# Ternary quantisation by rows on VectorE, and head outputs by quadrants of TensorE

**Profile.** One profiled execution on the slowest core, in us unless ns is written; L12 is line 12 of the kernel. 1 busy time (PEld: TensorE's weight loads), 2 busy tenths in 40 slices (PEclk: granted clock), 3 DMA queues, 4 the chain that ended last, 5 costly groups with the idle time before them and its releaser, 6 DMA issues. The chain is left out here.

```text
span 555.9 us, 12028 instructions; the slowest of 8 cores (551.0 to 555.9 us)
## 1 busy us (share of the span) xinstructions
PE 478.4 (86%) x4906; PEld 379.2 (68%) x4906; DVE 409.8 (74%) x860; ACT 293.0 (53%) x485; POOL 183.3 (33%) x140
## 2 busy tenths in 40 slices
PE   3969768999975977979899989778999979997997
PEld 3757656998854853446788867666788867775785
DVE  4498797668596968787966486786967699778663
ACT  2424334456583765826657454454587454554543
POOL 0226201373774403310222113332234321263553
PEclk9988878999997988999999999999999999999999
DMA  8600004100000000003000000405300000000000
GB/s 214 218 2 1 1 2 121 57 1 0 2 1 1 2 2 0 1 1 86 1 3 2 3 1 1 133 2 155 91 2 2 1 3 2 2 1 1 0 20 19
DMA packets 6932, 16.10 MB, mean 29 GB/s; under 512 B 1823, under 2 KB 3295, under 8 KB 6622
## 3 DMA queue, kind: packets, MB, share of 16 engines
q1 hardware_dynamic: 6878, 15.34, 9.2%
HBM read 14.81 MB, written 0.52 MB: 28 GB/s over the span
## 5 line engine op out<-in xcount | busy, mean ns | idle before, releaser
L1109 POOL TENSOR_TENSOR probL<-probL,invL 128x1024 f32<-128x1024 f32 x16 | 30.4, 1902 | 133.3 <-DVE invL L1404 133.3
L2298 POOL TENSOR_TENSOR h_loM<-hM,h_hiM 126x512 fp32r<-126x512 f32 x28 | 36.3, 1296 | 45.0 <-ACT h_hiM L2423 45.0
L1351 ACT ACTIVATE projL<-bank 128x512 f32<-128x512 f32 x64 | 37.9, 598 | 18.9 <-PE bank L1154 9.6
L1245 PE MATMUL bank<-probTL,valuesL 64*64 64x64 f32 x1024 | 36.7, 222 | 0.2
L1245 PEld LDWEIGHTS bank<-probTL,valuesL 64*64 64x64 f32 x1024 | 32.9, 134 | 5.3 <-issue 1.1
L2038 PEld LDWEIGHTS bank<-w2T,hM 128*128 128x128 f32 x288 | 34.7, 193 | 2.2 <-ACT hM L2099 0.6
L2038 PE MATMUL bank<-w2T,hM 128*128 128x128 f32 x288 | 35.3, 276 | 0.0
L2099 ACT ACTIVATE hM<-bank,ahead_scales 128x512 f32<-128x512 f32 x36 | 23.4, 683 | 21.6 <-PE bank L367 21.4
L1280 ACT ACTIVATE headT_hiL<-bank 128x512 fp32r<-128x512 f32 x32 | 17.4, 595 | 28.5 <-PE bank L1245 28.5
L2017 POOL TENSOR_TENSOR accM<-accM,partM 128x512 f32<-128x512 f32 x16 | 21.3, 1334 | 31.7 <-DVE partM L2123 28.8
L2504 DVE TENSOR_TENSOR tM<-bank,siluM 126x512 f32<-126x512 f32 x28 | 19.3, 689 | 16.4 <-PE bank L367 12.5
(11 more groups left out here) (313 smaller groups left out, 1466.5 us busy)
## 6 DMA issues: line engine op xcount, KB each, us to landing
ahead_second<-in_L0w SPq DMA_DIRECT2D x2, 1152.0 KB, 13.0
ahead_second<-in_L3gate SPq DMA_DIRECT2D x1, 882.0 KB
ahead_second<-in_L3up SPq DMA_DIRECT2D x1, 882.0 KB
ahead_second<-in_L3down SPq DMA_DIRECT2D x1, 882.0 KB
ahead_second<-in_L3owner SPq DMA_DIRECT2D x1, 661.5 KB
x<-in_x SPq DMA_DIRECT2D x2, 256.0 KB, 6.6
wqL<-in_L0wq SPq DMA_DIRECT2D x1, 512.0 KB, 5.9
woL<-in_L0wo SPq DMA_DIRECT2D x1, 512.0 KB, 10.7
```

Source lines behind the costliest of these rows:

```text
L1109: nc.gpsimd.tensor_tensor(segments(prob[:, n % 2, :]), segments(prob[:, n % 2, :]), per_segment(inv[:, n % 2, :]), ALU.mult).then_inc(*pro ...
L1245: last = nc.tensor.matmul(o_bank[odd * dh:(odd + 1) * dh, t % 2, place:place + SEQ], values[ctx, n % 3, 2 * (t // 2) + b, 2 * pair + odd, ...
L1351: nc.scalar.activation(proj[:, u, :], bank[f"P{u}"][:, :], ACT.Copy, scale=scale if u % 2 == 0 else 1.0).then_inc(*P_kept.add())
L2298: nc.gpsimd.tensor_tensor(h_lo[:, a % SLOTS, :], h[:, a % 3, :], h_hi[:, a % SLOTS, :].bitcast(F32), ALU.subtract).then_inc(*lo_ready.add())
```

**Timings so far.**

| | before |
|---|---|
| median of 3 runs | 558.32 us (556.78 to 560.31) |
| the profiled execution's own time | 557.55 us |
| its span, slowest core | 555.9 us (cores 551.0 to 555.9) |
| PE busy | 478.4 us (86%), 4906 matmuls |
| DVE busy | 409.8 us (74%), 860 instructions |
| ACT busy | 293.0 us (53%) |
| POOL busy | 183.3 us (33%) |
| granted TensorE clock, 8 cores | 0.959 to 0.967 |

**Task.**

```python
x = x + L0_xattn(layernorm(x), ctx);  x = x + L0_ffn(layernorm(x))      # ... L1 to L3 likewise

def attention(x, context):                       # L0: h = 8, C = 128; L2, L3: h = 16, C = 64
    q, k, v = x @ Wq, context @ Wk, context @ Wv                        # split into heads
    attn = softmax(einsum('bqhc,bkhc->bhqk', q, k) * scale)
    return einsum('bhqk,bkhc->bqhc', attn, v).reshape(B, Tq, h * C) @ Wo

def _bit_quant(W):                               # L0_ffn: w1 and w2, of shared and of experts
    scale = clip(mean(abs(W), axis=-1, keepdims=True), 1e-05)
    return clip(round(W / scale), -1.0, 1.0) * scale
```

**Change tried.** The division of W by the scale goes from GpSimd to VectorE, row by row with the row's scale as a scalar operand, and takes one bound of the clipping with it; the next pass takes the other bound and adds 1.5 x 2^23, which rounds. That constant is taken off later: for w1 in ScalarE's copy after the transposes, for w2 in the pass that multiplies by the scale, in place of "times scale, minus W" and a later "plus W". In the first attention the transposes of the second token group go to bank 2, the split of tokens reads PSUM directly, and VectorE's passes are placed in other slots. In the paired attentions, and only there, the loops of the head outputs are nested anew.

```diff
-    def divide(self, pool, m):
+    def divide_rows(self, dve, m):
-        self.nc.gpsimd.tensor_tensor(Q, W, per_row(r), ALU.mult).then_inc(*self.divided.add())
-    def round_rows(self, dve, m):
+        for n in range(18 * P // width):
+            last = self.nc.vector.tensor_scalar(Q[:, n, :], W[:, n, :], r[:, n:n + 1], 1.0, ALU.mult, ALU.min)
+        last.then_inc(*self.quantised.add())
+    def round_on_grid(self, dve, m):
-        vector.tensor_scalar(Q, Q, 12582912.0, 12582912.0, ALU.add, ALU.subtract).then_inc(*self.quantised.add())
-        vector.tensor_scalar(Q, Q, -1.0, 1.0, ALU.max, ALU.min).then_inc(*self.quantised.add())
-    def take_weight_off_w2(self, dve):
+        self.nc.vector.tensor_scalar(Q, Q, -1.0, WHOLE, ALU.max, ALU.add).then_inc(*self.quantised.add())
+    def scale_w2(self, dve):
         for n in range(9):
-            last = self.nc.vector.scalar_tensor_tensor(out=Q[:, n, :], in0=Q[:, n, :], scalar=s[:, n:n + 1],
-                                                       in1=W[:, n, :], op0=ALU.mult, op1=ALU.subtract)
+            last = self.nc.vector.tensor_scalar(Q[:, n, :], Q[:, n, :], WHOLE, s[:, n:n + 1], ALU.subtract, ALU.mult)
-    def add_weight_to_w2(self, dve):
-        self.nc.vector.tensor_tensor(Q, Q, W, ALU.add).then_inc(*self.quantised.add())
...
-                                  bank[:, 0:len(chunks) * P], ACT.Copy).then_inc(*self.kept[0].add())
+                                  bank[:, 0:len(chunks) * P], ACT.Identity, bias=self.c.minus_whole[:, :])\
+            .then_inc(*self.kept[0].add())
...
-    xt_bank, first_xt_bank, last_xt_bank = c.bank[0], c.bank[7], c.bank[5]
+    xt_bank, first_xt_bank, last_xt_bank = c.bank[2], c.bank[7], c.bank[5]
... first attention, GpSimd
-        pool.wait_ge(*xT_split.at(4))
-        c.ahead.divide(pool, 0)
         multiply(1, 1)
-        c.ahead.divide(pool, 1)
... TensorE
                 if turns:
-                    pe.wait_ge(*S_read.at(m + 1))
                     transpose_group(nc, pe, c, xt_bank, i + 1, xh_ready, xt_done)
-                if not turns:
-                    pe.wait_ge(*S_read.at(m + 1))
-                    scores(m, i, slot, k, 0)
+                pe.wait_ge(*S_read.at(m + 1))
+                scores(m, i, slot, k, 0)
-                if turns:
-                    pe.wait_ge(*S_read.at(m + 1))
-                    pe.wait_ge(*xT_ready.at(i + 2))
-                    scores(m, i, slot, k, 0)
... ScalarE (for group 0 likewise)
+                if k == Q - 1 and i + 1 < NG:
+                    keep_high_tokens(nc, act, c, xt_bank, i + 1, 1 - slot, xt_done, xT_ready)
                 keep_projection(m, 3, step)
-                    keep_transposed(nc, act, c, xt_bank, i + 1, 1 - slot, xt_done, xT_ready)
... VectorE (for group 0 likewise)
                 if m:
                     maxima(m - 1, (step - 1) % 2)
-                    if m < 3:
-                        c.ahead.find_scales(dve, m - 1)
+                if m == 1:
+                    keep_low_tokens(nc, dve, c, xt_bank, 1, 1, xT_ready, xT_split)
+                if m == 2:
+                    c.ahead.find_scales(dve, 1)
+                if m == 3:
+                    c.ahead.divide_rows(dve, 1)
+                if m:
                     totals(dve, m - 1, (step - 1) % 2)
+                if m == 1:
+                    c.ahead.find_scales(dve, 0)
+                if m == 3:
+                    c.ahead.round_on_grid(dve, 1)
                 keep_value(m, 1, step)
+                if m == 0:
+                    normalise_group(nc, dve, c, 1, xh_ready, xt_done)
                 if m == 2:
-                    c.ahead.round_rows(dve, 0)
+                    c.ahead.divide_rows(dve, 0)
+                    c.ahead.round_on_grid(dve, 0)
                 if m == 3:
-                    c.ahead.round_rows(dve, 1)
-                    c.ahead.take_weight_off_w2(dve)
+                    c.ahead.scale_w2(dve)
+                    add_output(dve, NG - 2)
                 keep_value(m, 3, step)
-                if m == 0:
-                    first_scales.roots(dve, 1)
-                    normalise_group(nc, dve, c, 1, xh_ready, xt_done)
-                if k == Q - 1 and i + 1 < NG:
-                    split_transposed(nc, dve, c, i + 1, 1 - slot, xT_ready, xT_split)
... paired attentions
-    def output(pe, n, odd):
+    def output(pe, n, pair):
-        for s in (2 * odd, 2 * odd + 1):
-            pair = s % 2
-            for t in range(G):
-                for b in range(2):
+        for half in range(2):
+            for b in range(2):
+                for t in range(2):
+                    for odd in range(2):
... first feed-forward
-                    c.ahead.add_weight_to_w2(dve)
```

More of the change, by code:

```diff
@@ L24 @@
 ROOT_GUESS = float(0x5F3759DF)
+WHOLE = 1.5 * 2 ** 23
 NEWTON_STEPS = 3
@@ L46, in __init__ @@
         self.bn = sb("bn", [P, G, 6])
-        self.one = sb("one", [P, 1])
+        self.one, self.minus_whole = sb("one", [P, 1]), sb("minus_whole", [P, 1])
         self.ident = sb("ident", [P, P])
@@ L134, in __init__ @@
             sem(n) for n in ("ahead_small_in", "ahead_narrow_in", "ahead_piecewise_in", "ahead_masked_in"))
-        self.quantised, self.divided = sem("ahead_quantised"), sem("ahead_divided")
+        self.quantised = sem("ahead_quantised")
         self.wv, self.wo = first[0:CTX, 0:1024], first[:, 1024:2048]
@@ L220, in find_scales @@
         vector.reciprocal(r, s).then_inc(*self.quantised.add())
-    def divide(self, pool, m):
+    def divide_rows(self, dve, m):
         W, Q, s, r, width, per_row = self.rows_of(m)
-        pool.wait_ge(*self.quantised.at(3 * m + 3))
-        self.nc.gpsimd.tensor_tensor(Q, W, per_row(r), ALU.mult).then_inc(*self.divided.add())
-    def round_rows(self, dve, m):
-        vector = self.nc.vector
+        dve.wait_ge(*self.quantised.at(3 * m + 3))
+        for n in range(18 * P // width):
+            last = self.nc.vector.tensor_scalar(Q[:, n, :], W[:, n, :], r[:, n:n + 1], 1.0, ALU.mult, ALU.min)
+        last.then_inc(*self.quantised.add())
+    def round_on_grid(self, dve, m):
         W, Q, s, r, width, per_row = self.rows_of(m)
-        dve.wait_ge(*self.divided.at(m + 1))
-        vector.tensor_scalar(Q, Q, 12582912.0, 12582912.0, ALU.add, ALU.subtract).then_inc(*self.quantised.add())
         dve.wait_ge(*self.quantised.at(7 + 2 * m))
-        vector.tensor_scalar(Q, Q, -1.0, 1.0, ALU.max, ALU.min).then_inc(*self.quantised.add())
-    def take_weight_off_w2(self, dve):
+        self.nc.vector.tensor_scalar(Q, Q, -1.0, WHOLE, ALU.max, ALU.add).then_inc(*self.quantised.add())
+    def scale_w2(self, dve):
         W, Q, s, r, width, per_row = self.rows_of(1)
@@ L241, in take_weight_off_w2 @@
         for n in range(9):
-            last = self.nc.vector.scalar_tensor_tensor(out=Q[:, n, :], in0=Q[:, n, :], scalar=s[:, n:n + 1],
-                                                       in1=W[:, n, :], op0=ALU.mult, op1=ALU.subtract)
+            last = self.nc.vector.tensor_scalar(Q[:, n, :], Q[:, n, :], WHOLE, s[:, n:n + 1], ALU.subtract, ALU.mult)
         last.then_inc(*self.quantised.add())
-    def add_weight_to_w2(self, dve):
-        W, Q, s, r, width, per_row = self.rows_of(1)
-        dve.wait_ge(*self.quantised.at(11))
-        self.nc.vector.tensor_tensor(Q, Q, W, ALU.add).then_inc(*self.quantised.add())
 class TernaryWeights:
@@ L269, in turn @@
         else:
-            pe.wait_ge(*ahead.quantised.at(12))
+            pe.wait_ge(*ahead.quantised.at(11))
         for u, n in enumerate(self.batches[b]):
@@ L511, in gpsimd @@
         nc.gpsimd.memset(c.one[:, :], 1.0).then_inc(*one_set.add())
-        pool.wait_ge(*one_set.at(1))
+        nc.gpsimd.memset(c.minus_whole[:, :], -WHOLE).then_inc(*one_set.add())
+        pool.wait_ge(*one_set.at(2))
         for g in range(NG):
@@ L736, in scalar @@
                                  ACT.Copy, scale=scale).then_inc(*hi_kept.add())
-        keep_transposed(nc, act, c, first_xt_bank, 0, 0, xt_done, xT_ready)
+        keep_high_tokens(nc, act, c, first_xt_bank, 0, 0, xt_done, xT_ready)
         for g in range(NG):
@@ L813, in vector @@
         keep_low_queries(1)
-        split_transposed(nc, dve, c, 0, 0, xT_ready, xT_split)
+        keep_low_tokens(nc, dve, c, first_xt_bank, 0, 0, xT_ready, xT_split)
         keep_low_folded(0)
@@ L818, in vector @@
         first_scales.moments(dve, 1)
+        first_scales.roots(dve, 1)
         def find_maxima(n, prob_slot):
@@ L848, in group @@
                     maxima(m - 1, (step - 1) % 2)
-                    if m < 3:
-                        c.ahead.find_scales(dve, m - 1)
+                if m == 1:
[5 more added lines that the diff above has]
+                if m:
                     totals(dve, m - 1, (step - 1) % 2)
+                if m == 1:
+                    c.ahead.find_scales(dve, 0)
+                if m == 3:
+                    c.ahead.round_on_grid(dve, 1)
```

(32 more changed lines are left out.)

**Estimate beforehand.** VectorE was taken to set the pace in the first attention, TensorE in the paired ones. From 558.3 us, 6.5 and 12 came off, giving 539.8, predicted as 540 us, range 531 to 549.

**Outcome.** The kernel now needs 2.9% less time.

| | before | after |
|---|---|---|
| median of 4 runs | 558.55 us (556.78 to 560.31) | 541.99 us (540.73 to 543.29) |
| the profiled execution's own time | 557.55 us | 541.11 us |
| its span, mean of eight cores | 553.2 us | 535.5 us |
| its span, slowest core | 555.9 us | 539.5 us |

The ratio is 0.9707, with a 95% interval of 0.9676 to 0.9738: faster by 2.9%. Left out of every median and ratio here are three executions in which two cores of one die stood at a lower granted clock and ran some 7 to 13 us longer than the rest: one of the kernel before (568.70 us) and one each of two kernels of the experiments (553.73 and 561.38 us).

A forecast was written before the change was run, and what follows sets the result against it.

The forecast's parts named there:

- 6.5 us from the first attention: First attention and first feed-forward: regained TensorE waits of 3 + 2.9 + 1.9 = 7.8 us, cut to 6.5 for overlap.
- 12 from the paired ones: Paired attentions: 16.3 us from faster head outputs, less a quarter given back, leaving 12 us.
- The outputs' own price: Paired attentions: 32 output products alternating four quadrants fall from 1.20 to 0.69 us; over 32 halves, 16.3 us.
- What the paired attentions give back: Paired attentions: VectorE, ScalarE and GpSimd must keep up with shorter steps; a quarter of 16.3 us given back.
- the wait behind the rounding passes: First attention: TensorE waits 7.6 us before two transposes of probabilities, copies queuing behind rounding; 3 us taken back.
- the wait for the tokens' bank: First attention: second group's token transposes wait 2.9 us for bank 0; moving to free bank 2 saves 2.9 us.
- the first feed-forward's addition: First feed-forward: an addition for which TensorE waited 1.9 us is dropped, saving 1.9 us.
- the nearest row: First attention: row divisions priced after a 128-column normalisation, 473 ns; 18 cost 8.5 us, or 4.3 at half price.
- the second matrix loses a rounding pass: First attention: second matrix loses a pass, its division falls into the exponentials' wait; 3 of 7.6 us taken back.
- These waits partly hide one another: First attention and first feed-forward: the regained waits overlap, so their 7.8 us sum counts as only 6.5.
- The strongest way to slower: Outputs sharing a row half don't overlap; divisions cost 12.8 us against 7 credited: about 564 us; slower had chance 0.02.

**Why the prediction was right in its total and wrong in two of its terms.**

The kernel went from 558.55 to 541.99 us; the forecast was 540, as 6.5 us from the first attention and 12 from the paired ones. The main cause is the one named, less VectorE work ahead of TensorE in the first attention and head outputs that alternate four quadrants, and runs show both parts: with the new loops of the outputs alone the kernel gained 6.8 us (550.95 against 557.73), with everything but them 7.9 us (549.84). But where the trace has the two terms, they came out as 12.6 us (up to the first addition to x in the first feed-forward) and 7.0 us (paired attentions) on the mean of the cores, and two later stretches that nobody had reckoned with took back about 2 us on the mean, and more on some cores. The sum was close because the errors cancelled: that is luck.

**The outputs' own price: right.** The forecast let 32 outputs fall from 1.20 to 0.69 us, since 32 scores, which alternate all four quadrants, took 0.69. They take 0.69. TensorE's busy time on all 1024 of them fell from 36.7 to 21.4 us, 15.3 less against 16.3 forecast.

**What the paired attentions give back: mis-sized.** A quarter of 16.3 us was to be given back, leaving 12. With the new nesting alone the kernel gained 6.8 us, and the paired part of the changed kernel fell by 7.0 (209.5 to 202.5). Over half was lost, in two ways. First, only 12 of the 16 steps have their outputs between two blocks of scores; in eight of those the stretch from the first scores to the second fell from about 5.6 to 4.57 us, in the other four by 0.8, some 11.4 us in all on core 2. The last two steps of each attention run in the next stage's prologue, where something else sets the pace: on core 2 the outputs of the two steps start 7.87 us apart in layer 2, before and after. Second, the steps in which VectorE has other work ahead of the maxima grew by about as much as the others shrank: in layer 2's step with the normalisation, second scores to next first scores went from 4.70 to 5.72 us. In all, TensorE's wait for VectorE to take the maxima off, and so free the scores' banks, rose from 4.7 to 9.0 us. 11.4 - 4.3 = 7.1, against 7.0 measured. VectorE's and then TensorE's timeline on core 2 of the kernel after show such a step; what is in brackets is the wait before it and its releaser:

```profile
262.41 2.56 DVE L304 TENSOR_SCALAR xh<-x,stats,rstd 128x128 f32<-128x128 f32 x4
...
264.89 1.28 DVE L1283 TENSOR_TENSOR headT_loL<-bank,headT_hiL 128x512 fp32r<-128x512 f32 x2
...
266.09 1.21 DVE L1384 TENSOR_REDUCE neg_maxL<-bank 128x16 f32<-128x1024 f32 x1
...
267.34 1.23 DVE L1389 TENSOR_TENSOR probL<-bank,neg_maxL 128x1024 f32<-128x1024 f32 x1
```

```profile
262.99 0.69 PE L1147 MATMUL bank<-projL 64*64 64x64 f32 x32
...
268.71 0.51 PE L1147 MATMUL bank<-projL 64*64 64x64 f32 x18 [1.42 <-DVE probL L1389]
```

VectorE goes from the normalisation to the low parts, the maximum and the subtraction without a gap, and TensorE stands 1.42 us for the last of them. With three quarters of that normalisation left out, this stretch fell to 4.82 us and the wait in all from 9.0 to 7.3 us, so this part of the cause is shown; the rest of the 4.3 us (low parts of weights and of heads ahead of the maxima) is read from the timelines only.

**The first attention: the waits right, the clock left out.** The forecast was 3 us of the wait behind the rounding passes, 2.9 of the wait for the tokens' bank, 1.9 of the first feed-forward's addition, 7.8 together, shaved to 6.5 because the waits hide one another. The first addition to x came 12.6 us earlier: 0.4 before the first scores, 4.5 up to the transposes of step 2's probabilities, 0.9 and 3.4 in the two stretches behind, 3.4 up to that addition. From the first scores to that addition TensorE's idle time fell from 15.3 to 7.7 us on the mean of the cores, so 7.6 us: the waits came back in full. The wait behind the rounding passes fell from 7.6 to 5.1 us in the whole change and to 4.2 with the quantisation alone, so the 3 us were well sized, and the other two waits are gone. The other 4.6 us are a term that the forecast didn't have: TensorE's busy time on the same 900 products fell from 86.0 to 81.4 us, at a higher granted clock. From the first scores to the transposes of step 2's probabilities, on to those of step 3, on to the last ones and on to the addition it was 0.91, 0.97, 0.82 and 0.92 before, and 1.00, 1.00, 0.95 and 0.97 after, on the mean of the cores. The same product behind step 3's transposes, core 2, first before, then after, shows what the clock does to its price:

```profile
61.00 0.63 PE L367 MATMUL bank<-xT_lo,A_hiL 128*96 128x512 f32 x1
```

```profile
51.28 0.39 PE L361 MATMUL bank<-xT_lo,A_hiL 128*96 128x512 f32 x1
```

Of the prices, the divisions were taken after the nearest row, 473 ns for 128 columns, or half of it. 18 of them took 4.94 us, near the lower bound of 4.3, although the first one is held up by about 1.3 us beside GpSimd's multiplication: the other 17 follow at 0.20 us each. The forecast said that the second matrix loses a rounding pass; both lose one, and four passes of 11.9 us became two of 2.7.

**"These waits partly hide one another": wrong in sign.** The token part (the second group's transposes in bank 2, the split read from PSUM, the normalisation earlier) and the quantisation (divisions by rows on VectorE, fewer passes) help one another: the first addition to x came 4.4 us earlier with the one alone, 4.5 with the other, 11.4 with both. In the time of the slowest core it is plainer still. With the token part alone the kernel gained 3.1 us, with the quantisation alone nothing (ratio 1.0006, interval 0.9977 to 1.0034), with both 7.9. The token part alone leaves two rounding passes that meet GpSimd's work (2.73 and 5.07 us, where one alone takes 1.36). The quantisation alone puts the scales' pass behind totals that wait 4.06 us for exponentials, and so delays the tokens' low parts, for which TensorE then waits.

**Not in the forecast: layer 1's attention.** Nothing is changed there, yet some cores lose up to 5 us in it. All eight cores took 64.6 to 65.1 us before; six took 64.2 to 65.7 after, and two 69.9. In the profiled executions, cores with 67.8 us or more are found in all five kernels that have the new quantisation and in none of the three that don't; with the token part alone, whose cores arrive 4.4 us earlier, none took over 65.7. The windows of 8 us, kernel after, first core 2 (a slow one), then core 0 (window, length, busy us of PE, PEld, DVE, ACT, POOL, granted clock, DMA share, GB/s):

```profile
151.00:159.00 8.00, 1.98 (x36) 1.51 (x32) 7.58 (x18) 1.26 (x2) 3.41 (x4) 0.74 0.00 0
159.00:167.00 8.00, 7.98 (x29) 5.83 (x30) 3.20 (x3) 4.36 (x7) 2.48 (x3) 0.50 0.00 0
167.00:175.00 8.00, 8.00 (x90) 7.27 (x91) 4.06 (x5) 4.92 (x7) 3.04 (x3) 0.69 0.01 2
```

```profile
151.00:159.00 8.00, 2.29 (x7) 1.61 (x8) 6.40 (x17) 0.60 (x1) 3.40 (x4) 0.62 0.00 0
159.00:167.00 8.00, 8.00 (x68) 6.76 (x67) 4.49 (x5) 5.75 (x9) 1.27 (x2) 0.74 0.01 2
167.00:175.00 8.00, 7.99 (x102) 6.36 (x101) 7.14 (x10) 7.01 (x11) 6.07 (x6) 1.00 0.00 0
```

In the first window TensorE is idle for about three quarters of the time on both, while VectorE normalises. Then it is busy throughout on both, but core 2 is granted 1.2 GHz (0.50) for the whole second window, core 0 a mean of 0.74 in it and the full 2.4 GHz in the third. The metric is that of the slowest core, so this eats into what the first layer won: with the quantisation alone 4.5 us were won by the end of the first layer, four of eight cores lost 3 to 5 us here, and the time didn't move. Which cores are hit differs from kernel to kernel; what decides it was not found.

**The strongest way to slower** (outputs of one row half don't overlap, divisions at 473 ns slowed by GpSimd, 564 us) fell on both counts. Four quadrants gave the full 0.69 us, and even 16 outputs in turn within one row half made 32 of them fall to 0.97 us. All 27 divisions took 7.4 us, against 12.8 at 473 ns; GpSimd's multiplication did hold up the first of them, by about 1.3 us.

**What to carry to other kernels.**

When TensorE gets faster by a few tenths of a microsecond in every step, count the steps in which another engine already has work ahead of what frees the banks: there the gain turns into a wait, here 4.3 of 11.4 us. Two changes in one pipeline stage need not add up: time each alone and both together before one is dropped as worthless, as the quantisation alone would have been (0 us alone, 4.8 more on top of the token part). When waits of TensorE go, look at its busy time too: here the same products took 4.6 us less, on top of 7.6 us of idle time. And the time of the slowest core pays for any clock loss behind an idle stretch, so a gain upstream is read on all cores, at the end of each stage.

**What the runs showed of the hardware.**

**Small float32 products, 64 by 64, by order of issue.** 32 of them took 1.20 us where they stayed in one column half, two in a row on each of its two quadrants; 0.97 us in turn on two column halves of one row half (16 on each row half); and 0.69 us in turn on all four quadrants. Why two quadrants of a row half lie in the middle is open, and two in a row was not tried apart from the choice of the quadrants. The Trainium skill, page "TensorEngine Tiling (Array Packing)", section "Tiling Modes", says that tiles work independently and that different ones can load weights and multiply at the same time; the direction of the three times agrees with it.

**VectorE beside GpSimd.** A tensor_scalar pass of VectorE over 128 x 2304 float32 in SBUF took 1.36 us alone. One that started 1.29 us into a division of GpSimd took 5.07, and ended 1.22 us after the division. A division of 128 columns that met a multiplication of GpSimd took 1.60 us, until that had ended, and the next ones 0.27. GpSimd suffers as well, as the timeline of the kernel after shows for a multiplication that starts 0.16 us into a rounding pass of VectorE, 2.89 us where it otherwise takes 1.90; the pass itself took 1.30:

```profile
56.05 2.89 POOL L522 TENSOR_TENSOR probL<-probL,invL 128x1024 f32<-128x1024 f32 x1 [11.66 <-DVE invL L686]
```

By these times, the one that came second in each pair did almost nothing until the first was through. Not every operation of VectorE is held up: in the kernel before a tensor_reduce over 128 x 2304 took 2.54 us although GpSimd was dividing during the first 1.8 us of it, and another took 2.54 with GpSimd idle. The Trainium skill, page "GPSIMD Engine Reference", section "1. Specifications", says that GpSimd shares its SBUF interfaces with VectorE and contends with some of VectorE's instructions; the trace agrees in both directions.

**The granted clock after an idle stretch.** After 8 us with TensorE busy for about 2, cores of the same execution got the full clock back at different times: core 0 stood at a mean of 0.74 in the next 8 us and 1.00 in those that followed, core 2 at 0.50 and 0.69. With the same instructions core 0 took 65.7 us for layer 1's attention and core 2 took 69.9.
